# Seven small VectorE steps of a token choice, moved within the attention loop's iterations

## The edit

The first batch's steps `gate_norm`, `gate_rep`, the scan over the ties, `ties_choose`, `ties_pick`, `ties_spread` and the two parts of `indices` leave their place in the middle of VectorE's iteration (between `row_max(G, 0)` and `at_low(G-4, 1)`). They are put at the end of an iteration, behind `add_out`: the first two in the same iteration (91, 92), the others at the end of the iteration before the one that they stood in (117, 119, 121, 122, 124, 125). The instructions themselves, and all other engines' orders, stay as they are. In the second batch's choice the order stays too, as the scan followed `ties_count(1)` at once.

```diff
-    M_NORM, M_REP, M_SCAN, M_CHOOSE, M_PICK, M_SPREAD, M_IDX = 91, 92, 118, 120, 122, 123, (125, 126)
+    G_EXP, G_NORM, G_REP = 90, 91, 92
+    G_TIES, G_LIM, G_OFF, G_BD, G_TOK = 117, 119, 121, 122, 123
...
-            def ties_scan(b):
-
                 dve.wait_ge(tie_step, 11 * b + 2)
                 dve.tensor_tensor_scan(ec[b], eq[b], eq[b], 0.0, ALU.add, ALU.max).then_inc(tie_step, 1)
...
                 if exists(r) and r % GT == GT - 1:
                     u_low(r // GT)
-                if G == M_NORM:
-                    gate_norm(0)
-                if G == M_REP:
-                    gate_rep(0)
-                if G == M_SCAN:
-                    ties_scan(0)
-                if G == M_CHOOSE:
-                    ties_choose(0)
-                if G == M_PICK:
-                    ties_pick(0)
-                if G == M_SPREAD:
-                    ties_spread(0)
-                if G in M_IDX:
-                    indices(0, M_IDX.index(G))
                 if exists(G - LAG_T2):
                     at_low(G - LAG_T2, 1)
                 row_max(G, 1)
...
                 if G == G_SSQ:
                     ln_sums()
+                if G == G_NORM:
+                    gate_norm(0)
+                if G == G_REP:
+                    gate_rep(0)
...
                 if G == G_TIES:
                     ties_count(0)
+                if G == G_LIM:
+                    ties_choose(0)
+                if G == G_OFF:
+                    ties_pick(0)
+                if G == G_BD:
+                    ties_spread(0)
+                if G - 1 in G_CUM:
+                    indices(0, G_CUM.index(G - 1))
...
             ties_count(1)
-            ties_scan(1)
```

More of the change, by code:

```diff
@@ L76, in build @@
     G_GATE = 89
-    G_EXP = 90
+    G_EXP, G_NORM, G_REP = 90, 91, 92
     G_ROWS = (95, 99)
@@ L80, in build @@
     G_VOTES = [102 + 2 * lv for lv in range(LEVELS)]
-    G_TIES, G_LIM, G_OFF, G_TOK = 117, 119, 121, 123
+    G_TIES, G_LIM, G_OFF, G_BD, G_TOK = 117, 119, 121, 122, 123
     G_CUM = (123, 124)
     G_GATHER = 126
-    M_NORM, M_REP, M_SCAN, M_CHOOSE, M_PICK, M_SPREAD, M_IDX = 91, 92, 118, 120, 122, 123, (125, 126)
     WINDOW = [G_GATE, *G_VOTES, G_LIM, G_OFF, G_TOK]
```

## What the kernel has to compute

```python
A1 = einsum('bhqd,bhkd->bhqk', Q1, K1) * scaling
A2 = einsum('bhqd,bhkd->bhqk', Q2, K2) * scaling
attn = softmax(A1) - lam * softmax(A2)
O = einsum('bhqk,bhkd->bhqd', attn, V)
O = O / sqrt(mean(O * O) + EPS) * rms_scale * (1 - LAMBDA_INIT)
x = layernorm(X + einsum('bne,de->bnd', O, Wo))
probs = softmax(x @ gate_w)                 # per token, over 8 experts
top_p, top_idx = top_k(probs.T, 256)        # per batch and expert
h = gelu(x[top_idx] @ w1); y = (h @ w2) * top_p
x = layernorm(x + scatter_add(y, top_idx))
```

## Baseline

| | us |
|---|---|
| median of three executions | 937.03 |
| lowest to highest | 936.77 to 938.53 |
| the profiled execution's own time | 938.53 |
| span of the profile | 936.8 |
| TensorE (PE) busy | 880.6 (94%) |
| VectorE (DVE) busy | 712.8 (76%) |
| ScalarE (ACT) busy | 752.0 (80%) |
| GpSimd (POOL) busy | 642.9 (69%) |
| chain that ended last, share of PE | 81% |

### One profiled run, no edit

How to read it: one execution, slowest core, us unless ns; L and a number is a source line. 1 busy time by engine, 2 the same in 40 slices (tenths; PEclk the granted TensorE clock), 3 DMA queues, 4 the chain that set the end, 5 groups by cost and what they waited for, 6 DMA issues and landing times.

```text
span 936.8 us, 15079 instructions
## 1 busy us (share of the span) xinstructions
PE 880.6 (94%) x4670; PEld 745.0 (80%) x4672; DVE 712.8 (76%) x1208; ACT 752.0 (80%) x1462; POOL 642.9 (69%) x1023
## 2 busy tenths in 40 slices
PE   6899999999999999999999999999999999776865
PEld 4678888888888888888888888888888887676854
DVE  6777777777777777777787777789998885696754
ACT  4888888888888888888888878888888896765642
POOL 3766777676767677777778767677676777388851
PEclk9999999999999999999999999999999999767997
DMA  5000000000000000000102010000000002152241
GB/s 163 2 29 1 29 1 29 1 29 1 29 1 25 5 12 18 1 29 1 29 1 74 1 30 1 29 4 29 1 18 1 18 1 68 42 141 32 46 68 45
DMA packets 42271, 25.44 MB, mean 27 GB/s; under 512 B 5408, under 2 KB 40256, under 8 KB 42192
## 3 DMA queue, kind: packets, MB, share of 16 engines
q1 hardware_dynamic: 38864, 21.20, 7.8%
q0 software_dynamic: 3328, 3.28, 2.1%
HBM read 20.14 MB, written 4.33 MB: 26 GB/s over the span
## 4 chain that ended last, share of the span: by engine, by line
PE 81%; DVE 4%; POOL 4%; issue 3%; ACT 3%; DMA 2%; SPq 0%; POOLq 0%; DVEq 0%; ACTq 0%
PE t_ps L1468 11%; PE ring_a L1431 6%; PE ring_a L1433 6%; PE ring_a L1432 6%; PE ring_b L1433 6%; PE ring_b L1431 6%; PE u_ps L1431 6%; PE ring_b L1432 6%; PE u_ps L1433 6%; PE u_ps L1432 6%; PE o_ps L1431 3%; PE o_ps L1432 2%; PE o_ps L1433 2%; PE x_ps L1431 1%; PE x_ps L1433 1%
## 5 line engine op out<-in xcount | busy, mean ns | idle before, releaser
L586 POOL TENSOR_TENSOR attn<-prob 128x1024 f32<-128x1024 f32 x128 | 307.1, 2399 | 178.3 <-ACT prob L724 169.7
L970 DVE TENSOR_TENSOR at_lo<-t_ps,at_hi 128x512 fp32r<-128x512 f32 x253 | 173.9, 687 | 92.7 <-ACT at_hi L707 92.6
L963 DVE TENSOR_REDUCE negmax<-ring_a 128x1 f32<-128x1024 f32 x128 | 156.7, 1224 | 62.3 <-PE ring_a L1433 60.4
L707 ACT ACTIVATE at_hi<-t_ps 128x512 fp32r<-128x512 f32 x253 | 151.6, 599 | 41.5 <-PE t_ps L1468 40.9
L963 DVE TENSOR_REDUCE negmax<-ring_b 128x1 f32<-128x1024 f32 x128 | 156.0, 1219 | 1.7 <-PE ring_b L1433 0.9
L1468 PE MATMUL t_ps<-ident,attn 128*128 128x128 f32 x1012 | 152.5, 273 | 3.7 <-DVE at_lo L970 3.5
L724 ACT ACTIVATE prob<-prob,coef 128x1024 f32<-128x1024 f32 x128 | 147.6, 1153 | 2.6 <-POOL coef L548 2.6
L1468 PEld LDWEIGHTS t_ps<-ident,attn 128*128 128x128 f32 x1012 | 125.3, 140 | 28.8 <-DVE at_lo L970 8.0
L718 ACT ACTIVATE prob<-ring_a,negmax 128x1024 f32<-128x1024 f32 x128 | 142.9, 1116 | 5.8 <-DVE negmax L963 5.2
L718 ACT ACTIVATE prob<-ring_b,negmax 128x1024 f32<-128x1024 f32 x128 | 142.5, 1113 | 1.2 <-DVE negmax L963 1.2
L1431 PE MATMUL ring_b<-xt_hi,q_hi 128*128 128x512 f32 x256 | 111.5, 436 | 2.2 <-ACT prob L718 2.2
(11 more groups left out here) (440 smaller groups left out, 1861.4 us busy)
## 6 DMA issues: line engine op xcount, KB each, us to landing
wq_s<-in_L_attn_Wq SPq DMA_DIRECT2D x16, 128.0 KB, 2.5
wk_s<-in_L_attn_Wk SPq DMA_DIRECT2D x16, 128.0 KB, 2.6
wv_s<-in_L_attn_Wv SPq DMA_DIRECT2D x16, 128.0 KB, 2.1
wvt_s<-in_L_attn_Wv_T SPq DMA_DIRECT2D x16, 128.0 KB, 2.5
wot_s<-in_L_attn_Wo_T SPq DMA_DIRECT2D x16, 128.0 KB, 2.6
raw_a<-in_L_ffn_w SPq DMA_DIRECT2D x8, 256.0 KB, 3.1
attn<-in_L_ffn_w SPq DMA_DIRECT2D x8, 256.0 KB, 3.1
xres<-in_L_attn_X SPq DMA_DIRECT2D x2, 512.0 KB, 8.1
```

The lines of the kernel that those rows point to most:

```text
L586: pool.tensor_tensor(attn[:, t % AB, :], prob[:, t % 2, 1, :], prob[:, t % 2, 0, :], ALU.add).then_inc(attn_ready, 1)
L707: act.activation(at_hi[:, g % 2, half * GT:(half + 1) * GT, c], t_bank(t, half)[:, :].rearrange("p (k q) -> p k q", q=P), ACT.Copy).then_i ...
L963: dve.tensor_reduce(negmax[:, par, m:m + 1], ring[m][:, :], axis=AX.X, op=ALU.max, negate=True).then_inc(negmax_ready, 1)
L970: dve.tensor_tensor(at_lo[:, g % 2, k, c], t_bank(t, half)[:, :].rearrange("p (k q) -> p k q", q=P), at_hi[:, g % 2, k, c].bitcast(F32), A ...
```

## Measured

Slower: a run takes 0.79% more time than it did.

The changed kernel took 945.04 us in the median of four executions (943.84 to 946.27), against 937.66 us (936.77 to 938.53) for the kernel before: 7.38 us more, ratio 1.0079, 95% interval 1.006 to 1.0097. It is slower, by 0.8%.

A forecast was written before the change was run, and what follows sets the result against it. TensorE was taken to bound the kernel where the change acts. Nothing was to be won, and new TensorE waits of 0 to 0.5 us were added to 937.03 us: forecast 937.1 us, within 935.6 to 938.6 us.

The forecast's parts named there:

- TensorE bounds the stretch: Iterations 89 to 93 and 120 to 126: TensorE busy 35.00 of 35.00 and 46.00 of 46.00 us, without waits.
- only a new wait of TensorE can move the time: The change adds and removes no work, so only new TensorE waits count, 0 to 0.5 us in sum.
- the old place cost nothing: Moved steps' old place on VectorE, idle a sixth to a quarter of its time there: nothing to win by leaving it.
- the steps keep their lengths in the new place: Behind add_out, ties_pick was priced at its old 1.02 us, the other pieces at 0.29 to 0.88 us.
- The sum of 0 to 0.5 us of new waits: TensorE's transposes behind at_low: ties_pick leaves 0.08 us, the other pieces push 0 to 0.2 us each.
- The slower end: Pieces miss their gaps and push at_low past the transposes' start: about 940 us; slower by over 0.2% had chance 0.09.
- the indices come some 3 us earlier and start nothing by it: Second indices ready at about 766 instead of 769.44 us; gather still starts at 773.77, behind GpSimd's combine.

## Afterwards

### Why the prediction was wrong

**The main cause.** The seven moved steps came to stand beside GpSimd's combine, a `tensor_tensor` of 2.40 us over two SBUF inputs, and instructions of VectorE with two SBUF inputs (and one `tensor_scalar` from SBUF to SBUF) that come behind its start stand until it ends. Six small instructions (one each in `gate_norm`, the scan, `ties_choose`, `ties_pick` and the two parts of `indices`) take 0.17 to 0.35 us in the old place and took 2.50, 2.50, 2.07, 1.87, 1.76 and 1.72 us, 11.0 us more in all. The gaps of VectorE absorbed a part; the rest delayed the `at_lo` that frees the transposes' bank, and TensorE, which never waited in iterations 89 to 126 before, waited six times, once behind each of the six, for 6.4 us in all. That is most of the 7.38 us measured (937.66 to 945.04 us). With the steps left in the new place and only the combine made to wait until they are done, the kernel took 939.14 us beside 937.85 us for the kernel before, and all of these waits were gone. So the lock between the two engines is shown to be the main cause, and the new place and the later combine together are worth 1.3 us (0.5 to 2.3 us by the interval).

The Trainium skill, page "SBUF — State Buffer", section "Who interferes with whom", says that VectorE and GpSimd share one pair of SBUF ports as an exclusive lock, taken by a VectorE instruction with two SBUF inputs (against a GpSimd instruction that reads SBUF) or in a mode that uses both ports, and that the order of issue decides who is blocked. The traces agree on the two inputs and on the order: three multiplications of 20 elements with two inputs were held until the combine's end (2.56 us together), three reductions with one input took 0.32 us, and the `ties_spread` multiplication took 0.68 us in front of a combine and 2.63 us behind one. A `tensor_scalar` with one tensor input was held too (2.50 us), and a copy stretched the combine (2.96 us); that fits the second case, but no row shows the mode.

**That TensorE bounds the stretch, and that only a new wait of TensorE can move the time: right in the main.** It was busy for all of it before, and of the 7.81 us that the loop lost in the trace, 6.36 us are waits of TensorE for `at_lo`; the rest stands in longer matmul rows of the same engine.

**That the old place cost nothing: right.** There was nothing to win. What was not seen is why the old place is free: it stands behind `row_max(G, 0)`, a reduction with one input, by the end of which the combine is over. In the kernel before, the combine ran from 742.97 to 745.37 us and `ties_pick`, the largest of the moved steps, began at 745.66 us; in all eight iterations the combine had ended 0.3 to 1.8 us before the moved step began.

**That the steps keep their lengths in the new place: wrong, and this is the step that failed.** The sum of 0 to 0.5 us of new waits took `ties_pick` with the 1.02 us of the old place, put it into an idle gap of 0.69 us ahead of `at_lo` and found 0.08 us left before TensorE's transposes. In the new place its four instructions took 3.25 us (746.92 to 750.17), and TensorE waited 1.68 us behind them. The new waits came to 6.4 us. The gap was measured on VectorE alone. The gap of VectorE at the end of an iteration is the very time in which GpSimd's combine runs, so it is free only for instructions that don't meet it. For those the sum was sound: three reductions put there in 16 iterations took 0.32 us together and added no wait.

**The slower end (940 us, half of 5.7 us turned into waits): too low and for the wrong reason.** It bounded the loss by the length of what was moved, and 11.0 us of standing still were never in that length. The chance of 0.09 for slower was accordingly far too small.

**That the indices come some 3 us earlier and start nothing by it: the first half wrong in the changed kernel, the second right.** The first indices came at 768.78 us instead of 764.28 us, later and not earlier, since that step was held too. With the combine made to wait, the second were ready 2.4 us earlier than in the kernel before (767.01 instead of 769.44 us), and the gather that reads them did not start earlier (774.56 instead of 773.77 us), as it stood behind the combine.

**What stays open.** The kernel with the combine held back is 1.3 us slower than the one before, and the one with three reductions 1.8 us, though in the traces both are only 0.2 us behind at the start of iteration 127. Of the first, 0.6 us can be seen just behind that, where TensorE waits 0.78 us for `xres` instead of 0.21 us, since the delayed combine made GpSimd late with its next factor. No run tells where the rest comes from, and the 7.38 us may hold a part of the same kind. It is also open why TensorE's matmul rows are 1.45 us longer in the stretch with the six waits; the loop lost 7.81 us there in the trace, 6.36 us of it as idle time of TensorE.

### What to carry to other kernels

An idle gap of VectorE was usable here only for instructions that GpSimd's instruction in the same gap doesn't hold; put the two engines' timelines side by side before pricing a move. Where the same instruction has two lengths in a profile, look whether the long one ends together with an instruction of the other engine. If small two-input instructions must stand there, let them start first, by clearly more than 0.1 us, or make the large GpSimd instruction wait for them when it has slack. Here that brought the time from 7.38 us above the kernel before down to 1.3 us above it.

### What the runs showed of the hardware

- The size of the held instruction has no part in the loss: 8 elements per partition took 1.72 and 1.87 us and 64 elements 1.76 to 2.50 us. The end of the GpSimd instruction sets it.
- `scalar_tensor_tensor` and `tensor_tensor_scan` over SBUF inputs were held like `tensor_tensor` (2.50 and 1.76 us instead of 0.27 and 0.28 us), and so was a `tensor_scalar` from SBUF to SBUF over 256 fp32 columns (2.50 instead of 0.35 us). Not held were `tensor_reduce`, `tensor_scalar` with an accumulator (0.27 us within a combine), and `at_lo`, one of whose two inputs lies in PSUM (0.69 us from 743.76 us, within the combine of the kernel before that ran from 742.97 to 745.37 us).
- The lock works both ways: a copy of 0.69 us that began 0.24 us ahead stretched the combine from 2.40 to 2.70 us. Which side loses hung on a lead of 0.1 to 0.3 us, so that one and the same step cost nothing in one kernel and 1.24 us of TensorE's time in another. Where the two start 0.02 us apart in the profile, its order of starts was the wrong way round both times.
